# Cosine products laid down four times, and the first FFN layer on four row groups of TensorE

## What was changed

The products are copied by VectorE into a zeroed tile with four copies of 16 columns, 32 columns apart. Turned, they lie on partitions 0, 32, 64 and 96 onward. The first layer's weights are loaded as four parts to the same partitions, by four loads, so that each quarter's matmul uses its own 32 rows of the array; each writes a PSUM bank of its own, and the transposes share the first of these.

```diff
-SMALL_LOADS = 13 * 16
+SMALL_LOADS = 16 * 16
...
+    ROWS = P // NFC
...
-        qT = sb("qT", [NQ, CT * P])
+        prods_q = sb("prods_q", [P, CT, NFC, ROWS])
+        qT = sb("qT", [P, CT * P])
...
-        qT_bank = bank("qT_bank", [P, CT * P])
-        h_bank = [bank(f"h_bank{b}", [P, CT * P]) for b in range(2)]
+        h_bank = [bank(f"h_bank{f}", [P, CT * P]) for f in range(NFC)]
+        qT_bank = h_bank[0]
...
-                if c >= 1:
-                    dve.wait_ge(qT_psum, c)
...
                 nc.vector.tensor_tensor_scan(ang[:, :], runs_q[:, :], begins_q[:, :], 0.0, ALU.mult,
                                              ALU.add).then_inc(q_ready, 1)
+                dve.wait_ge(q_ready, 2 * c + 1)
+                if c == 0:
+                    dve.wait_ge(blank_runs, 1)
+                else:
+                    dve.wait_ge(qT_psum, c)
+                nc.vector.tensor_copy(prods_q[:, :, :, 0:NQ], ang[:, :].rearrange("p (t n) -> p t n", n=NQ).unsqueeze(2)
+                                      .broadcast_to((P, CT, NFC, NQ))).then_inc(q_ready, 1)
...
+            nc.gpsimd.memset(prods_q[:, :, :, :], 0.0)
...
-                nc.scalar.copy(qT[:, :], qT_bank[0:NQ, :]).then_inc(qT_sbuf, 1)
+                nc.scalar.copy(qT[:, :], qT_bank[:, :]).then_inc(qT_sbuf, 1)
...
-                    last = nc.tensor.transpose(qT_bank[0:NQ, k * P:(k + 1) * P], ang[:, k * NQ:(k + 1) * NQ],
-                                               const["ident"][:, :])
+                    last = nc.tensor.transpose(qT_bank[:, k * P:(k + 1) * P],
+                                               prods_q[:, k, :, :].rearrange("p f n -> p (f n)"), const["ident"][:, :])
...
-                    if c * NFC + f >= 2:
-                        pe.wait_ge(h_sbuf, c * NFC + f - 1)
-                    nc.tensor.matmul(h_bank[f % 2][:, :], const["w1T"][:, f * P:(f + 1) * P], qT[:, :],
+                    rows = slice(f * ROWS, f * ROWS + NQ)
+                    nc.tensor.matmul(h_bank[f][:, :], const["w1T"][rows, :], qT[rows, :],
                                      start=True, stop=True).then_inc(h_psum, 1)
...
-            w1T=sb("w1T", [NQ, FFN]), w2T=sb("w2T", [P, NFC, C]), b1=sb("b1", [P, NFC]))
+            w1T=sb("w1T", [P, P]), w2T=sb("w2T", [P, NFC, C]), b1=sb("b1", [P, NFC]))
...
-            small = [(const["w1T"][:, :], ins["L0_attn_a_w1"]),
+            small = [(const["w1T"][f * P // NFC:f * P // NFC + NQ, :], ins["L0_attn_a_w1"][:, f * P:(f + 1) * P])
+                     for f in range(NFC)]
```

More of the change, by code:

```diff
@@ L301, in cosines_of_q @@
                 if c >= 1:
-                    act.wait_ge(q_ready, c)
+                    act.wait_ge(q_ready, 2 * c - 1)
                 split_cosines(runs_q[:, :], begins_q[:, :], turns[:, :], NQ).then_inc(cos_q, 1)
@@ L314, in stage @@
                         act.wait_ge(h_psum, c * NFC + f + 1)
-                        nc.scalar.activation(hT[:, f, :], h_bank[f % 2][:, :], ACT.Relu,
+                        nc.scalar.activation(hT[:, f, :], h_bank[f][:, :], ACT.Relu,
                                              bias=const["b1"][:, f:f + 1]).then_inc(h_sbuf, 1)
@@ L340, in turn_q @@
             def turn_q(c):
-                pe.wait_ge(q_ready, c + 1)
+                pe.wait_ge(q_ready, 2 * c + 2)
                 for k in range(CT):
-                    last = nc.tensor.transpose(qT_bank[0:NQ, k * P:(k + 1) * P], ang[:, k * NQ:(k + 1) * NQ],
-                                               const["ident"][:, :])
+                    last = nc.tensor.transpose(qT_bank[:, k * P:(k + 1) * P],
+                                               prods_q[:, k, :, :].rearrange("p f n -> p (f n)"), const["ident"][:, :])
                 last.then_inc(qT_psum, 1)
@@ L1448, in _ @@
         def _(sp):
-            small = [(const["w1T"][:, :], ins["L0_attn_a_w1"]),
-                     (const["w2T"][:, :, :], ins["L0_attn_a_w2"].rearrange("(f p) c -> p f c", p=P)),
+            small = [(const["w1T"][f * P // NFC:f * P // NFC + NQ, :], ins["L0_attn_a_w1"][:, f * P:(f + 1) * P])
+                     for f in range(NFC)]
+            small += [(const["w2T"][:, :, :], ins["L0_attn_a_w2"].rearrange("(f p) c -> p f c", p=P)),
                      (const["b1"][:, :], ins["L0_attn_a_b1"]), (w["wg"][:, :], ins["L0_ffn_Wg"])]
```

## What the kernel has to compute

```python
def quantum_circuit(v):
    return jnp.cumprod(jnp.cos(v), axis=-1)
x = layernorm(x)                                    # 4096 tokens x 128, float32
attn_out = quantum_circuit(x.reshape(B, T, 16, 8)).reshape(B, T, 128)
x1 = layer_norm(x + attn_out, gamma1, beta1)
q = quantum_circuit(x1[..., :16])                   # 16 products a token
h = jnp.einsum('btq,fq->btf', q, w1) + b1           # 16 -> 512
ffn_out = jnp.einsum('btf,cf->btc', jax.nn.relu(h), w2) + b2
out = layer_norm(x1 + ffn_out, gamma2, beta2)
```

## Baseline

| what | value |
|---|---|
| median of 3 runs | 837.19 us (835.32 to 838.6) |
| profiled execution | 837.17 us, span 835.1 us |
| TensorE busy in the span | 560.9 us (67%) |
| VectorE, ScalarE, GpSimd busy | 480.7, 394.0, 499.8 us |
| TensorE, 100 to 120 us | 17.13 of 20 us busy, granted clock 0.81 |
| TensorE, 140 to 160 us | 17.73 of 20 us busy, granted clock 0.67 |

### Profiler output for the unedited kernel

The page is one execution under the profiler, slowest core; times in us unless marked ns, Lnnn a source line. Parts: engine busy times, 40 slices in busy tenths (PEclk is TensorE's granted clock), DMA queues, the critical chain, the costliest instruction groups (busy, mean ns, idle before and its releaser), DMA issues. The chain is left out here.

```text
span 835.1 us, 17197 instructions
## 1 busy us (share of the span) xinstructions
PE 560.9 (67%) x5170; PEld 457.0 (55%) x5171; DVE 480.7 (58%) x1659; ACT 394.0 (47%) x755; POOL 499.8 (60%) x497
## 2 busy tenths in 40 slices
PE   0098899710029995662799999999997820099980
PEld 0055557510029994331577777777776820099980
DVE  2378888359614441881777878788784950034422
ACT  1467776541014442353477777878775200034430
POOL 3556786217836664463777787878775617546660
PEclk9986767755559998796699999999999855589995
DMA  9970000001112221476123233232300001122216
GB/s 204 177 215 1 0 2 1 0 0 41 44 36 67 64 69 53 112 204 191 33 91 98 86 91 94 88 95 86 102 32 1 1 7 54 41 62 66 66 50 204
DMA packets 65650, 61.16 MB, mean 73 GB/s; under 512 B 6496, under 2 KB 58976, under 8 KB 63312
## 3 DMA queue, kind: packets, MB, share of 16 engines
q1 hardware_dynamic: 52624, 47.21, 22.4%
q0 software_dynamic: 4544, 9.35, 3.3%
q10 hardware_dynamic: 8448, 4.20, 1.8%
HBM read 35.49 MB, written 22.88 MB: 70 GB/s over the span
## 5 line engine op out<-in xcount | busy, mean ns | idle before, releaser
L1195 POOL TENSOR_TENSOR t_weighted<-t_weighted,t_top 128x1024 f32<-128x1024 f32 x96 | 181.1, 1894 | 51.8 <-DVE t_top L1155 36.3
L1217 ACT ACTIVATE t_probs<-t_turned 128x512 f32<-128x512 f32 x192 | 104.3, 601 | 17.9 <-PE t_turned L1096 17.9
L682 DVE COPY e_up_w<-w 128x512 f32 x78 | 33.4, 428 | 124.6 <-PE e_hid_bank L716 58.0
L653 POOL DMA_INDIRECT expert_out<-e_yt,e_number x78 | 84.2, 1079 | 34.6 <-issue 34.6
L1096 PE MATMUL t_turned<-ident,t_weighted 128*128 128x128 f32 x768 | 100.9, 274 | 0.5 <-ACT t_probs L1217 0.5
L708 PE MATMUL e_xT_bank<-ident,e_xt 128*128 128x128 f32 x78 | 22.9, 296 | 114.6 <-DMA e_xt<-slots 114.2
L533 POOL DMA_INDIRECT slots<-routed,slot x64 | 67.3, 1051 | 46.6 <-DVE slot L487 27.7
L1163 DVE CUSTOM_DVE_ANT_0 t_weighted<-t_score,table 128x256 f32<-128x256 f32 x256 | 93.3, 421 | 2.9 <-PE t_turned L1096 2.9
L1210 ACT ACTIVATE t_score<-t_score 128x1024 f32<-128x1024 f32 x64 | 65.3, 1020 | 54.1 <-PE t_score L1086 54.1
L716 PE MATMUL e_hid_bank<-e_xT,e_up_w 128*128 128x128 f32 x624 | 87.1, 285 | 0.3 <-DVE e_xT L671 0.3
L1096 PEld LDWEIGHTS t_turned<-ident,t_weighted 128*128 128x128 f32 x768 | 86.1, 141 | 2.2 <-POOL t_weighted L1195 0.8
(11 more groups left out here) (198 smaller groups left out, 1106.7 us busy)
## 6 DMA issues: line engine op xcount, KB each, us to landing
qs<-query_parts SPq DMA_DIRECT2D x48, 192.0 KB
ks<-key_parts SPq DMA_DIRECT2D x48, 192.0 KB
slots<-blank SPq DMA_DIRECT2D x2, 2515.5 KB, 27.0
e_xt<-slots SPq DMA_DIRECT2D x78, 64.5 KB, 1.8
query_parts<-p_split_q SPq DMA_DIRECT2D x16, 192.0 KB, 2.7
key_parts<-p_split_k SPq DMA_DIRECT2D x16, 192.0 KB, 3.8
values<-v_ones SPq DMA_DIRECT2D x16, 144.0 KB, 2.1
x<-in_L_attn_a_x ACTq DMA_DIRECT2D x8, 256.0 KB, 8.5
```

The source lines that it names most:

```text
L653: nc.gpsimd.indirect_dma_start(out=y_dram[:, :], out_offset=bass.IndirectOffsetOnAxis(ap=number[:, u:u + 1], axis=0), in_=yt[:, u, :], in_ ...
L1195: nc.gpsimd.tensor_tensor(view, view, tops[u % W][:, 0:heads].unsqueeze(2).broadcast_to((P, heads, (tile + 1) * P)), ALU.subtract).then_in ...
L1217: nc.scalar.activation(probs[u % 2][:, half * 512:(half + 1) * 512], turned_bank[half][:, :], ACT.Exp).then_inc(exped, 1)
```

## Timing with the edit

Slower: a run takes 0.79% more time than it did.

The changed kernel takes 843.34 us, the median of 20 runs (839.46 to 847.07), against 836.33 us before (20 runs): a ratio of 1.0079, 95% interval 1.006 to 1.0099. It is slower by 7.0 us. One of the 20 runs before took 977.39 us, and the ratio is taken without it. The forecast was 840.0 us with a range of 833.5 to 845.0; the time lies in the range, but slower by over 0.5% had the chance 0.38 and not the largest.

A forecast was written before the change was run, and what follows sets the result against it. The prediction took a loop through scan, transposes, ScalarE's copy and cosines, and the next mid norm to set the first block's period, not TensorE. Its terms, +8.7 + 1.2 - 4.5 - 2 = +3.4 us, gave 840.0 us, range 833.5 to 845.0.

The forecast's parts named there:

- slower by over 0.5%: Whole kernel: the outcome of being slower by over 0.5%, chance 0.38, against 0.48 for within 0.5% and 0.14 for faster.
- TensorE is not the limit and faster first-layer matmuls mostly lengthen its wait: First block: transposes wait for VectorE's scan, 3.15 us in one chunk; faster first-layer matmuls mostly lengthen TensorE's wait.
- the copy is held, with +8.7 us for eight chunks: Between scan and transposes: GpSimd's next addition holds VectorE's copy, about 1.2 us for seven chunks, 0.3 for the last, +8.7.
- three more loads add 1.2 us ahead of the block: Ahead of the first block: three more loads, at 0.43 us each to issue, add about 1.2 us.
- the last chunk gives back 4.5 us: Last chunk: first-layer matmuls fall from 6.21 to 1.5 us; held back by four activations, the end comes about 4.5 us earlier.
- freeing ScalarE from the first layer gives back some 2 us in the loop: Inside the loop, where the clock is low: ScalarE no longer waits for the first layer, giving back some 2 us.
- sum of +3.4 us: Whole kernel: +8.7 for copies, +1.2 for loads, -4.5 for the last chunk, -2 for ScalarE's waits, +3.4 us.

## Looking back

### Why the prediction was right in its range and too low in its size

**The main cause.** The copy of the products, which stands between VectorE's scan and TensorE's transposes on the loop that sets the period, is held by GpSimd's additions. It takes 0.29 us with GpSimd idle, in the last chunk, and 1.19 to 1.33 us in the seven others. With the products in PSUM and all else as in the change, every copy takes 424 or 425 ns and the kernel 836.59 us, as fast as before (0.9997, 0.9966 to 1.0029), where the change as made is at 1.0079; seven periods of the block took 111.17 us there and 116.18 in the change as made. TensorE's granted clock was as low there as in the changed kernel (0.59 from 120 to 140 us in both). With the copy and the wide transposes but the old matmuls the kernel took 846.99 us.

The Trainium skill describes this on "SBUF — State Buffer", section "Who interferes with whom": VectorE's copies can run in two-port modes that use a port pair shared with GpSimd, whoever comes first has it for the whole instruction, and an instruction of VectorE with at most one SBUF input outside those modes doesn't contend. The trace agrees: 1.19 to 1.33 us from SBUF against 424 ns from PSUM, under the same additions.

**Where the 8.06 us of the seven periods come from.** The loop of one period, from transposes to transposes, is cut into stretches at rows of the timeline. Each is summed over the seven periods, in us, less the same sum in the kernel before:

| stretch of the loop | copy alone, old matmuls | the change | copy from PSUM |
|---|---|---|---|
| from the end of the scan of products to the next transposes (the copy) | +7.9 | +8.2 | +3.2 |
| the scan of products, held less often | 0.0 | -1.6 | -1.6 |
| transposes, to the start of ScalarE's copy | +0.6 | +2.5 | +2.5 |
| from VectorE's scan ahead of the mid norm to GpSimd's power for that norm | +4.6 | +0.3 | +0.3 |
| VectorE's work between mid norm and cosines | 0.0 | -0.9 | -0.9 |
| all the rest | -0.4 | -0.4 | -0.4 |
| seven periods measured | +12.8 | +8.06 | +3.05 |

The last column but one shows what the change costs, the last what is left without the hold: the two differ in the copy alone. What is left, 3.05 us, is made up for by the end of the block, 3.1 us shorter. The first chunk came 0.5 us earlier in the profiled run of the change and 1.0 us earlier in that of the copy from PSUM.

The 2.5 us of the transposes are in the main the clock's. In the chunks after the first the granted clock over the four transposes was 1.00 before (the upper level, 2.4 GHz; 0.60 us for the four) but for one chunk with 0.50 (the lower, 1.2 GHz; 1.02 us), and 0.50 in all seven of the changed kernel (1.11 or 1.12 us). The wider transposes alone cost little: 0.66 us at a granted 1.00, in the kernel with the copy alone. This is worked out from rows and not isolated by a run: with eight extra transposes a chunk to keep TensorE busy the kernel took 840.97 us (1.0046, 1.0014 to 1.0078), the clock rose only part of the way, and the scans were held more often.

**Point by point.**

- *That TensorE is not the limit and faster first-layer matmuls mostly lengthen its wait*: right in the main. Its wait for the products rose to 4.51 us in one chunk, while the first layer fell to 2.09 us a chunk.
- *That the copy is held, with +8.7 us for eight chunks*: right. The eight copies measured 9.2 us. Left out was that the scans lost 1.6 us of their own holds.
- *That three more loads add 1.2 us ahead of the block*: wrong. The issue of the last load was over at 11.15 instead of 10.96 us, because other loads' issues became shorter, and GpSimd's wait for this load to land ended at 15.57 instead of 17.29 us. So the first scan came 1.7 us earlier, and with the copy behind it the first transposes came at 38.57 instead of 39.06 us. The added loads are not the cause of that gain: with the copy alone and a single load of the weights the wait ended at 15.27 us. Why it ended so late in the one profiled run before stays open.
- *That the last chunk gives back 4.5 us*: mis-sized; 2.6. The first layer was put at 1.5 us and took 2.09 at the low clock. Its four quarters end together, so that the first activation starts 2.11 us after the first matmul, where it was 1.16 before. From the second layer's start to the sum 7.67 us pass instead of 7.20.
- *That freeing ScalarE from the first layer gives back some 2 us in the loop*: wrong in what it brought. In the kernel before only one chunk had such a wait on the loop, and there it acted through GpSimd (the power for the mid norm is the last row; its input was ready at 76.68):

```profile
74.49 0.69 ACT L315 ACTIVATE a_hT<-a_h_bank,b 128x512 f32<-128x512 f32 x1 [1.02 <-PE a_h_bank L354]
...
76.52 0.16 DVE L158 TENSOR_SCALAR a_vare_mid<-a_mv_mid 128x4 f32<-128x4 f32 x1
...
76.79 1.26 POOL L256 TENSOR_TENSOR y<-y,gamma 128x512 f32<-128x512 f32 x1 [2.26 <-ACT y L328]
...
78.01 1.01 POOL L237 TENSOR_TENSOR a_rstd_mid<-a_vare_mid,minus_half 128x4 f32<-128x4 f32 x1
```

That chunk got 0.9 us back, and five others lost 0.2 to 0.3 us in the same stretch (25.2 us before in the seven periods, 25.5 after). The step also left out what the emptier TensorE does to the transposes: the granted clock fell from 0.81 to 0.61 (100 to 120 us), nearer to the lower of its two levels, for +2.5 us on the loop.

So the sum of +3.4 us came out low, and its errors partly cancelled, which is luck. The profiled spans differ by 6.1 us:

| term | forecast | profiled runs |
|---|---|---|
| copies, with the scans' holds | +8.7 | +7.8 |
| loads, up to the first scan | +1.2 | -1.7 |
| end of the block | -4.5 | -2.6 |
| the rest of the loop | -2 | +1.5 |
| after the block | 0 | +1.1 |
| sum | +3.4 | +6.1 |

The 1.1 us lies in later stages, which the change doesn't touch, and isn't explained.

### What to carry to other kernels

Before putting one more small VectorE instruction on a loop, read what GpSimd does at that moment: its price is the rest of GpSimd's instruction, here 1.2 us for a copy of 0.29, unless its input is moved to PSUM. And before speeding up an engine that waits anyway, see what else it has on the path; here TensorE's transposes on the loop took 2.5 us more, most of it by the lower clock, while the shorter first layer gave the seven periods next to nothing against the kernel before. With the old matmuls behind the copy, the stretch of the loop in which ScalarE's waits for the first layer act took 4.6 us more than before.

### What the runs showed of the hardware

Four row groups do run at once with float32 operands, two instructions to a matmul. The changed kernel's first layer in the last chunk, with shortest, median and longest duration in ns and the first and last start:

```profile
L361 PE MATMUL a_h_bank<-a_qT,w1T x8: 1056/1136/1217, 156.7 to 157.7; 16*128 16x512 f32 x8
```

Eight instructions of about 1.14 us fit in 2.09 us, two rounds of four. Before, the eight took 7.19 us in the chunk at 70.68, at the same granted clock of 0.50, one about every 0.90 us: 3.4 times as long. The Trainium skill, "TensorE: Matmul & The Clock Gate", section "Part 3: Packing small matmuls — row/col tiling", gives 3.07 times for four row tiles of 32 rows and 512 columns. This case's trace shows a little more, 3.4 times, with 16 rows in each tile.

With work taken from TensorE its granted clock was lower: with 12.84 instead of 17.13 us busy in 100 to 120 us it was 0.61 instead of 0.81, and with extra transposes and 15.04 us busy it was 0.69. The four transposes that came after a wait were slow in all eight chunks of the changed kernel. Busy time alone doesn't decide it: with the copy alone TensorE was busy 17.95 of the 20 us from 80 to 100 at a granted 0.59, before 18.11 us at 0.70.

A copy out of PSUM was steadier than one out of SBUF beside a busy GpSimd, 424 to 425 ns against 294 to 1329, although it is slower when nothing is in the way.
